# Gelu expert stage: low parts divided between GpSimd and VectorE, and the third stage's weights loaded in the graph mixer

## The diff under test

In the Gelu stage the low part of every fourth unit (unit number 3 modulo 4) is made on VectorE, with a semaphore of its own, and GpSimd makes the other three of four. VectorE's and GpSimd's programs for this stage are written out instead of looping. The weights of the third stage, ten loads of 256 KB and two of the gate's, are no longer issued between the ring's transfers of the Gelu stage but in the graph mixer, on the same queue, after the token loads and before the copy of the mixer's output.

```diff
@@ -45,7 +45,8 @@
 GBASE = [sum(GATED[:n]) for n in range(5)]
 PARTS = [e // PART for e in EXPERTS]
 PBASE = [sum(PARTS[:n]) for n in range(5)]
-LBASE = [n - 2 * l for l, n in enumerate(UBASE)]
+LBASE = [n - 2 * (l - (l > GELU_LAYER)) for l, n in enumerate(GBASE)]
+OWN = 3
 PLAG = 2
 LAG = 2 * PLAG
 NB = 4
@@ -458,8 +459,9 @@
             sp.wait_ge(S("shares_copied"), l + 1)
             sp.dma_start(shares[l].rearrange("h g e n -> (h g e) n"), share_rows).then_inc(S("shares_stored"), 16)
             sp.wait_ge(S("shares_stored"), 16 * (l + 1))
-            per = 2 * len(up_w[l + 1]) + 1 if l < 3 else 1
-            loads, done = PARTS[l + 1] * per if l < 3 else 0, 0
+            ahead = l in (0, 2)
+            per = 2 * len(up_w[l + 1]) + 1 if ahead else 1
+            loads, done = PARTS[l + 1] * per if ahead else 0, 0
             for p in range(SPREAD, pairs):
                 if p >= SPREAD + RING:
 
@@ -526,6 +528,13 @@
             nc.gpsimd.tensor_tensor(dn[:, es, 1, :], raw_of(l, n)[1], dn[:, es, 0, :].bitcast(F32), ALU.subtract)\
                 .then_inc(S("w_split"), 1)
 
+        def wait_low(eng, u):
+
+            if u % NB == OWN:
+                eng.wait_ge(S("own_lo"), u // NB + 1)
+            else:
+                eng.wait_ge(S("gelu_lo"), OWN * (u // NB) + u % NB + 1)
+
         def picked(q, e):
 
             return pick[:, q, e:e + 1].broadcast_to([P, P])
@@ -599,7 +608,10 @@
                     rows = slice(32 * q, 32 * q + 32)
                     nc.tensor.matmul(ps[:, 6 + half, :], b2hl[rows].rearrange("p a c -> p (a c)"), dispT[rows, :],
                                      start=True, stop=False, tile_position=(rows.start, 0))
-                pe.wait_ge(S("hid_lo"), LBASE[l] + u + 1)
+                if gelu:
+                    wait_low(pe, u)
+                else:
+                    pe.wait_ge(S("hid_lo"), LBASE[l] + u + 1)
                 for part in (hid_hi, hid_lo):
                     mm = nc.tensor.matmul(ps[:, 6 + half, :], dn[:, e], part[:, u % NB, :],
                                           start=(e == 0 and part is hid_hi and not gelu),
@@ -764,12 +776,22 @@
             base, U = UBASE[l], UNITS[l]
 
             def low(at, c, first):
-                pool.wait_ge(S("hid_hi"), at + (LBASE[l] + c + 1))
+                pool.wait_ge(S("hid_hi"), at + (base - 2 * l + c + 1))
                 if not (first and c < NB):
                     pool.wait_ge(S("w3_done"), at + (base + c - NB + 1))
                 nc.gpsimd.tensor_tensor(hid_lo[:, c % NB, :], hid[:, c % NB, :],
                                         hid_hi[:, c % NB, :].bitcast(F32), ALU.subtract).then_inc(S("hid_lo"), 1)
 
+            if l == GELU_LAYER:
+                for u in range(U - 2):
+                    if u % NB == OWN:
+                        continue
+                    pool.wait_ge(S("hid_hi"), base - 2 + u + 1)
+                    if u >= NB:
+                        pool.wait_ge(S("w3_done"), base + u - NB + 1)
+                    nc.gpsimd.tensor_tensor(hid_lo[:, u % NB, :], hid[:, u % NB, :],
+                                            hid_hi[:, u % NB, :].bitcast(F32), ALU.subtract).then_inc(S("gelu_lo"), 1)
+                return
             for c in range(BODY):
                 low(0, c, True)
             with nc.gpsimd.Fori(BODY, U - BODY, BODY) as at:
@@ -883,7 +905,9 @@
                     dve.wait_ge(S("act_done"), base + c + 1)
                 else:
                     dve.wait_ge(S("gated"), GBASE[l] + c + 1)
-                if c >= NB:
+                if c >= NB and gelu:
+                    wait_low(dve, c - NB)
+                elif c >= NB:
                     dve.wait_ge(S("hid_lo"), LBASE[l] + c - NB + 1)
                 nc.vector.tensor_tensor(hid[:, c % NB, :], ps[:, 4 + c % 2, :], gated[:, c % NB, :], ALU.mult)\
                     .then_inc(S("hid_done"), 1)
@@ -905,7 +929,10 @@
                         dve.wait_ge(S(f"ring{c // 2 % RING}"), at * 2 + 16 * RBASE[l])
                 else:
                     dve.wait_ge(S("gated"), at + (GBASE[l] + c + 1))
-                dve.wait_ge(S("hid_lo"), at + (LBASE[l] + c - NB + 1))
+                if gelu:
+                    wait_low(dve, at + c - NB)
+                else:
+                    dve.wait_ge(S("hid_lo"), at + (LBASE[l] + c - NB + 1))
                 nc.vector.tensor_tensor(hid[:, c % NB, :], ps[:, 4 + c % 2, :],
                                         ring[:, c // 2 % RING, c % 2, :] if gelu else gated[:, c % NB, :], ALU.mult)\
                     .then_inc(S("hid_done"), 1)
@@ -924,12 +951,22 @@
                     nc.vector.tensor_tensor(X[rows, cols], ps[64:128, 6 + half, :], X[rows, cols], ALU.add)\
                         .then_inc(S("x_updated"), 1)
 
+            def own_low(u):
+
+                dve.wait_ge(S("hid_hi"), base - 2 + u + 1)
+                if u >= NB:
+                    dve.wait_ge(S("w3_done"), base + u - NB + 1)
+                nc.vector.tensor_tensor(hid_lo[:, OWN, :], hid[:, OWN, :], hid_hi[:, OWN, :].bitcast(F32), ALU.subtract)\
+                    .then_inc(S("own_lo"), 1)
+
             def pair(at, c, sums=False):
                 if not gelu:
                     for half in range(2):
                         shared(at, c + half)
                 for half in range(2):
                     hidden(at, c + half)
+                if gelu and c % NB == 0:
+                    own_low(at + c - 1)
                 if sums:
                     residual(0)
 
@@ -940,17 +977,27 @@
                         gate(c + half)
                 for half in range(2):
                     weigh(c + half)
+                if gelu and c and c % NB == 0:
+                    own_low(c - 1)
                 if c == 0:
                     dve.wait_ge(S("shares_done"), l + 1)
                     nc.vector.tensor_copy(share_rows, ps[0:4 * EMAX, 7, :]).then_inc(S("shares_copied"), 1)
-            with nc.vector.Fori(BODY, mid, BODY) as at:
+            if gelu:
                 for c in range(0, BODY, 2):
-                    pair(at, c)
+                    pair(BODY, c)
+            else:
+                with nc.vector.Fori(BODY, mid, BODY) as at:
+                    for c in range(0, BODY, 2):
+                        pair(at, c)
             for c in range(0, BODY, 2):
                 pair(mid, c, sums=(c == LAG - 2))
-            with nc.vector.Fori(mid + BODY, U, BODY) as at:
+            if gelu:
                 for c in range(0, BODY, 2):
-                    pair(at, c)
+                    pair(mid + BODY, c)
+            else:
+                with nc.vector.Fori(mid + BODY, U, BODY) as at:
+                    for c in range(0, BODY, 2):
+                        pair(at, c)
 
             residual(1)
 
@@ -1481,6 +1528,8 @@
 
         def graph_sync(sp):
             z_load(sp, 0)
+            sp.wait_ge(S("z_loaded"), 16 * B)
+            ffn_load(sp, 2)
             z_store(sp, 0)
 
         def z_load(eng, h):
```

## The program it belongs to

```python
cw = zeros((N, E)).at[arange(N)[:, None], top2_idx].add(top2_vals)   # N = 2048 tokens, E = 8
def step(acc, params):
    w1, bb1, w2, bb2, we = params
    h = gelu(xf @ w1 + bb1, approximate=False)
    y = h @ w2 + bb2
    return (acc + we[:, None] * y, None)
out, _ = scan(step, zeros_like(xf), (W1, b1, W2, b2, cw.T))
```

## Where the time went without the edit

| what | value |
| --- | --- |
| time, median of 3 runs | 662.38 us |
| profiled execution: time, span | 667.88 us, 666.3 us |
| PE busy | 597.4 us (90%) |
| DVE (VectorE) busy | 492.7 us (74%) |
| ACT (ScalarE) busy | 410.0 us (62%) |
| POOL (GpSimd) busy | 349.5 us (52%) |
| mean granted TensorE clock, as a share of 2.4 GHz | 0.949 |

### Profiler output for the unedited kernel

The page is one execution under the profiler, slowest core; times in us unless marked ns, Lnnn a source line. Parts: engine busy times, 40 slices in busy tenths (PEclk is TensorE's granted clock), DMA queues, the critical chain, the costliest instruction groups (busy, mean ns, idle before and its releaser), DMA issues. The chain is left out here.

```text
span 666.3 us, 10424 instructions
## 1 busy us (share of the span) xinstructions
PE 597.4 (90%) x3123; PEld 443.7 (67%) x3123; DVE 492.7 (74%) x853; ACT 410.0 (62%) x800; POOL 349.5 (52%) x326
## 2 busy tenths in 40 slices
PE   7899999889999992889987867999999998999995
PEld 5577777467786761577653555777868666778674
DVE  3899995378889862795754464788898737888986
ACT  2769652356776762674786621767767735677673
POOL 4200023307897970102597324079979750799794
PEclk9899999999999996799899777799999999999999
DMA  2400004005976602002299300058988000677561
GB/s 43 82 1 1 2 1 80 0 1 149 233 197 162 188 11 33 0 2 46 46 231 208 61 1 0 1 141 224 243 205 223 16 1 0 162 189 190 164 186 35
DMA packets 56235, 62.64 MB, mean 94 GB/s; under 512 B 15800, under 2 KB 31296, under 8 KB 56192
## 3 DMA queue, kind: packets, MB, share of 16 engines
q1 hardware_dynamic: 55312, 61.31, 38.5%
q10 hardware_dynamic: 880, 0.79, 0.6%
HBM read 59.98 MB, written 1.05 MB: 92 GB/s over the span
## 5 line engine op out<-in xcount | busy, mean ns | idle before, releaser
L770 POOL TENSOR_TENSOR hid_lo<-area,hid_hi 128x512 fp32r<-128x512 f32 x216 | 275.0, 1297 | 85.7 <-ACT hid_hi L738 80.1
L730 ACT ACTIVATE ps<-ps 128x512 f32<-128x512 f32 x168 | 98.4, 586 | 64.0 <-DVE area L909 36.1
L909 DVE TENSOR_TENSOR area<-ps,area 128x512 f32<-128x512 f32 x192 | 123.2, 682 | 19.6 <-DMA area<-shares 12.3
L738 ACT ACTIVATE hid_hi<-area 128x512 fp32r<-128x512 f32 x216 | 134.6, 623 | 0.5 <-PE ps L604 0.2
L897 DVE TENSOR_TENSOR area<-ps,area 128x512 f32<-128x512 f32 x168 | 108.2, 686 | 27.2 <-PE ps L563 23.4
L560 PE MATMUL ps<-x,w_hi 128*128 128x512 f32 x384 | 125.8, 404 | 2.5 <-ACT ps L730 2.1
L563 PE MATMUL ps<-x,w_lo 128*128 128x512 f32 x384 | 122.0, 399 | 0.0
L604 PE MATMUL ps<-hid_hi,dn 128*128 128x512 f32 x216 | 92.3, 427 | 5.5 <-POOL hid_lo L770 5.5
L560 PEld LDWEIGHTS ps<-x,w_hi 128*128 128x128 f32 x384 | 72.8, 190 | 26.3 <-ACT ps L730 5.4
L604 PE MATMUL ps<-hid_lo,dn 128*128 128x512 f32 x216 | 85.8, 397 | 0.0
L563 PEld LDWEIGHTS ps<-x,w_lo 128*128 128x128 f32 x384 | 73.0, 190 | 16.9
(11 more groups left out here) (331 smaller groups left out, 946.2 us busy)
## 6 DMA issues: line engine op xcount, KB each, us to landing
area<-shares SPq DMA_DIRECT2D x96, 512.0 KB, 5.3
raw_up<-in_L_ffn_w SPq DMA_DIRECT2D x16, 256.0 KB, 6.5
area<-in_L_ffn_w SPq DMA_DIRECT2D x10, 256.0 KB, 7.9
raw_dn<-in_L_ffn_w SPq DMA_DIRECT2D x4, 256.0 KB, 5.9
shares<-area SPq DMA_DIRECT2D x4, 128.0 KB, 2.3
raw_up<-in_L_ffn_W SPq DMA_DIRECT2D x2, 256.0 KB, 7.1
out<-X SPq DMA_DIRECT2D x2, 256.0 KB, 3.3
X<-in_x SPq DMA_DIRECT2D x1, 256.0 KB, 3.9
```

Source lines behind the costliest of these rows:

```text
L730: nc.scalar.activation(act_s[:, c % 2, :] if early else ps[:, 4 + c % 2, :], ps[:, c % 2, :], ACT.Silu)\
L738: nc.scalar.activation(hid_hi[:, c % NB, :], hid[:, c % NB, :], ACT.Copy).then_inc(S("hid_hi"), 1)
L770: nc.gpsimd.tensor_tensor(hid_lo[:, c % NB, :], hid[:, c % NB, :], hid_hi[:, c % NB, :].bitcast(F32), ALU.subtract).then_inc(S("hid_lo"), 1)
L909: nc.vector.tensor_tensor(hid[:, c % NB, :], ps[:, 4 + c % 2, :], ring[:, c // 2 % RING, c % 2, :] if gelu else gated[:, c % NB, :], ALU.m ...
```

## Expected

The prediction took transfers to bound the Gelu stage's second half. Eight pairs falling from 27.6 to about 19 us gave 8.5 us, less 1.5 us deducted: 7 us saved, so 655.4 us, 8 times in 10 between 652.0 and 659.0 us.

## On the chip

Faster: a run takes 1.0% less time than it did.

| | before | changed |
| --- | --- | --- |
| median of 5 runs, us | 662.38 (662.19 to 663.95) | 657.45 (654.14 to 660.25) |
| ratio of the changed kernel's time to before's | | 0.9895, 95% interval 0.986 to 0.993 |
| profiled execution: time, span, us | 667.88, 666.3 | 657.45, 655.4 |

The ratio is 7.0 us of 662.4 (4.6 to 9.3); the difference of the medians is 4.9 us. So the change gains 5 to 7 us. The spans differ by more, 10.9 us: before's profiled execution was 5.5 us above its median, and 2.0 us of the difference lie ahead of the change, since the first stage's shares are stored at 153.0 us there and at 151.0 us in the changed kernel. So stages are compared by their lengths.

What follows compares the result with a forecast made beforehand.

Steps and rivals of the forecast that it cites:

- What bound the stage: Gelu stage, second half: bound by transfers, VectorE waiting 12.3 us for the ring because the third stage's weights share the engines.
- What the moved loads would cost in the graph mixer: Graph mixer, after the token loads: a dozen issues and some 15 us of transfer fit the queue's 48.5 us wait, costing nothing.
- What bounds next: Gelu stage: GpSimd at 1.25 us a unit would bind after transfers; with its work cut, ScalarE at 2.2 us a pair.
- The sum: Gelu stage, eight pairs: 27.6 us becomes 17.6 plus some 1.5 us for residual sums, about 19 us, so 8.5 us less.
- The deduction of 1.5 us: Gelu stage: 1.5 us taken off the saving for VectorE's subtraction holding ScalarE and for late ring transfers, leaving 7 us saved.
- the early pairs and the tail: Gelu stage, outside the eight pairs of the sum: left as they were, with no saving forecast.
- VectorE's new operation: Gelu stage: seven subtractions added on VectorE, estimated at 0.7 us each like its products, giving about 1.7 us a pair.
- The other side: Graph mixer's output copy held up, or VectorE's unrolled program stalling at fetches, with the ring still late: about 665 us; slower 0.03.

## Afterwards

### Why the prediction held

The prediction, 655.4 us with a range of 652 to 659 us, held: 657.45 us was measured, a ratio of 0.9895 to before's 662.38 us. The mechanism was right; that 7 us forecast met 7.0 us by the ratio (4.9 us by the medians) is in part luck, as the point on the sum says. Lengths below are of the Gelu stage, whose 32 units are worked off in 16 pairs, and of a stretch of it, from the first product of the eighth pair to that of the last. Point by point:

**What bound the stage.** It said that the second half of the Gelu stage was bound by transfers, because the third stage's weights shared the engines with the ring of gate shares. Shown: with the weights' loads moved and nothing else changed the kernel took 5.2 us less (ratio 0.9921, 0.9884 to 0.9959), and the stretch fell from 27.6 to 20.5 us. With only the low parts divided and the weights left in place it gained nothing (1.0033) and the stretch stayed at 28.2 us. The prediction cited 12.3 us of VectorE's waits for the ring; 4.0 us of them, before the sixth and seventh pairs, lie ahead of the stretch, and 8.3 us in it. The main cause of the measured gain is the 2.6 MB of weights taken out of the Gelu stage: 5.2 of the 7.3 us of the whole change. It is their transfers, not the queue that issues them: moving just the two gate loads, at which the queue had stood for 6.5 us, gave nothing (1.0010), while moving half of the weights made the stage 6.5 us shorter with that stop still there (the kernel 3.0 us less by the medians of all ten runs, 6.3 us by the ratio).

The size fits as well. These are estimates from windows, and the share in them adds up the times that packets took, so it can pass 1. In the graph mixer the weights came alone at 203 GB/s with a share of 1.22, so 2.6 MB take 13 us at that rate, or 16 us if the rate is scaled to a share of 1 (166 GB/s). The ring alone, 178 GB/s at a share of 0.60, could move at about 297 GB/s, so eight pairs (4.2 MB) take some 14 us. If all of the weights fell into the stretch the sum is 27 to 30 us; most of them did, and 27.6 us was measured. With half of the weights it is 21 to 22 us, and 21.5 us was measured. With none it is 14 us, less than the 19.5 us that the compute engines took, and transfers bind no more. The window in the graph mixer of the changed kernel, where the weights move alone (start and end, length, busy us of TensorE, its weight loads, VectorE, ScalarE and GpSimd, granted clock, share of the transfer engines, GB/s):

```profile
261.00:273.00 12.00, 5.97 (x22) 4.35 (x22) 9.39 (x15) 6.30 (x12) 2.23 (x1) 0.64 1.22 203
```

The Trainium skill, "DMA: Bandwidth & Descriptors", section "Why small descriptors are slow (HBM only)", says that each packet carries a fixed overhead, so that small pieces read from memory move slower. The traces agree in direction: the weights come in packets of 512 bytes and 256 bytes and moved at 203 GB/s with full engines, while the ring, in packets of 2 KB, is estimated at 297 GB/s. How much of this is the packets' size no run here separates.

**What the moved loads would cost in the graph mixer.** It said that they would cost nothing, as the queue waits there for 48.5 us. From the token loads to the output's copy the mixer is 52.8 us against 52.4 us; over the traces with loads moved 52.5 to 53.4 us. Held within 1 us.

**What bounds next.** It said GpSimd at 1.25 us a unit, and with a quarter of the low parts taken from it ScalarE at 2.2 us a pair. Both were shown: with the weights alone moved VectorE waits for GpSimd (5.3 us between 338 and 374 us), and the last three pairs start 2.5 us apart; in the changed kernel the last pairs start 2.2 us apart in the mean, ScalarE is busy without a gap from 351 to 359 us, and in the stretch VectorE does not wait for the ring.

**The sum.** 19.1 us were forecast for the stretch, 8.5 us less, and 19.5 and 19.2 us were measured in two traces, 8.1 and 8.4 us less. The deduction of 1.5 us for late ring transfers and for places where ScalarE would be held was nearly all unneeded. On the other side the early pairs and the tail (from the last pair's product to the stage's end), which it left as they were, gave 0.9 and 0.5 us in the trace. So the stage is 9.4 us shorter where 7 us were forecast, while the times show 7.0 us (4.6 to 9.3). The runs of the kernel scatter by 6 us, so the two are not told apart, and where the rest went is open; 0.4 us of it is the graph mixer. The deduction brought the forecast to the measured time, but not for the reason that it gave.

**The size of each part.** The sum did not split the gain. The weights carry most of it: moved alone they gave 5.2 us, where the whole change, run beside them, gave 7.3 us. Dividing the low parts adds 0.9 to 1.3 us in the stretch, and up to 2 us by the times, whose intervals overlap (0.9921 against 0.9890). Writing the programs out gave no difference (0.9921 with and without), though a wait of 2.3 us that VectorE shows in the kernel before had looked like its price; it stands before the twelfth pair, which that kernel has written out too.

**VectorE's new operation.** It was put at 0.7 us. It took 0.68 to 1.04 us, 0.93 us in the median, and cost nothing visible: VectorE was busy for 17.1 of 20 us and ScalarE for 18.4 us.

**The other side.** It named two ways to end slower: early weights that hold up the graph mixer's output copy, and a written-out program that stalls at fetching instructions. Neither came true: the mixer grew by 0.4 us, and with the weights moved the kernel took the same time with loops and written out (0.9921 in both).

### What to carry to other kernels

When a stage streams data from memory through a ring and waits for it, look at what else its queue moves in that stage, before giving its compute engines less to do: prefetches for later stages belong where the transfer engines are idle, and moving half may give much of the gain (here the stage became 6.5 us shorter with half moved and nothing else, 6.0 us with all moved and nothing else, one trace each). Relieving an engine that is not the bound yet (here GpSimd, ratio 1.0033 alone) pays only after the first bound is gone, and then only up to the next engine, here ScalarE at 1.1 us a unit against GpSimd's 1.25 us. And compare stages by their own lengths: the start of the first stage's ring moved by up to 5.6 us between traces of kernels that do not differ before it.

### What the runs showed of the hardware

An issue can be long without being the cause. The two gate loads of 4 KB took the queue 6.5 us in the full Gelu stage and 2.1 us in the graph mixer; with them moved away, the ring's next two issues took 4.45 and 3.19 us instead, and the kernel's time stayed (1.0010).

VectorE's subtraction of two operands in SBUF depends on what GpSimd does meanwhile. In the changed kernel it took 0.68 us where GpSimd stood still, and longer the longer a subtraction of GpSimd still ran beside it: 0.71 us with 0.16 us of overlap, 0.74 with 0.19, 0.93 with 0.38, 1.02 to 1.04 with 0.48 or 0.49. Each of these six ended 0.54 or 0.55 us after GpSimd's, and the two other traces with this subtraction show the same within 0.02 us for overlaps of 0.16 us and more. VectorE's products, with one operand in PSUM and one in SBUF, keep their 0.69 us meanwhile. VectorE, then GpSimd, for three of the cases:

```profile
333.30 0.74 DVE L959 TENSOR_TENSOR hid_lo<-area,hid_hi 128x512 fp32r<-128x512 f32 x1
...
349.53 0.68 DVE L959 TENSOR_TENSOR hid_lo<-area,hid_hi 128x512 fp32r<-128x512 f32 x1
...
353.70 1.04 DVE L959 TENSOR_TENSOR hid_lo<-area,hid_hi 128x512 fp32r<-128x512 f32 x1
```

```profile
332.19 1.30 POOL L792 TENSOR_TENSOR hid_lo<-area,hid_hi 128x512 fp32r<-128x512 f32 x1 [0.40 <-ACT hid_hi L750]
...
350.39 3.80 POOL L792 TENSOR_TENSOR hid_lo<-area,hid_hi 128x512 fp32r<-128x512 f32 x3 [2.27 <-ACT hid_hi L750]
354.78 3.79 POOL L792 TENSOR_TENSOR hid_lo<-area,hid_hi 128x512 fp32r<-128x512 f32 x3 [0.59 <-ACT hid_hi L750]
```

GpSimd's own subtractions kept their length, 1.28 to 1.31 us. The Trainium skill, "VectorE: DVE Perf Modes", section "Two Vector instructions with no wait between them", says that VectorE's second operand in SBUF is read through an interface shared with GpSimd. The durations agree with it; that this interface is what makes them longer was not tried by itself.
